# Three blocks of squares summed on VectorE ahead of one matrix product with ones, in an eight-core attention and feed-forward layer

**Profiler page.** How to read it: one execution, slowest core, us unless ns; L and a number is a source line. 1 busy time by engine, 2 the same in 40 slices (tenths; PEclk the granted TensorE clock), 3 DMA queues, 4 the chain that set the end, 5 groups by cost and what they waited for, 6 DMA issues and landing times.

```text
span 3064.0 us, 40214 instructions; the slowest of 8 cores (3034.4 to 3064.0 us)
## 1 busy us (share of the span) xinstructions
PE 2919.2 (95%) x13236; PEld 1327.0 (43%) x13504; DVE 1797.0 (59%) x2571; ACT 914.9 (30%) x1222; POOL 255.4 (8%) x480
## 2 busy tenths in 40 slices
PE   7999999999999998989999999999989998996999
PEld 3454444444444443434444444434434443442444
DVE  7565065766777767735526777667455545346336
ACT  3464342113234341224433434324233101110110
POOL 1000000000000000100000000000000001010000
PEclk9999999999999999999999999999989999998999
DMA  9677588877877779858867778877688887668656
GB/s 210 153 172 190 137 160 183 180 154 153 186 145 150 153 149 219 192 119 174 178 153 154 146 146 155 172 162 143 136 198 198 204 233 149 112 177 219 110 116 173
DMA packets 235338, 506.63 MB, mean 165 GB/s; under 512 B 17664, under 2 KB 115072, under 8 KB 231040
## 3 DMA queue, kind: packets, MB, share of 16 engines
q0 software_dynamic: 68544, 241.20, 49.2%
q1 hardware_dynamic: 157376, 210.41, 21.8%
q10 hardware_dynamic: 9216, 52.43, 5.3%
HBM read 616.17 MB, written 122.68 MB: 241 GB/s over the span
## 4 chain that ended last, share of the span: by engine, by line
PE 76%; DMA 9%; DVE 7%; issue 4%; ACT 2%; DVEq 0%; SPq 0%; ACTq 0%
PE ps L1028 59%; PE ps L959 10%; PE ps L985 5%; DMA ta<-spill_d 2%; DMA att<-ctx_d 2%; DVE ta L1666 2%; ACT att L1207 1%; DMA stg<-part_d 1%; DMA stg<-res_d 1%; DVE att L1602 1%; DMA xr<-part_d 1%; DMA xr<-res_d 1%; DVE att L1605 1%; DMA res_d<-att 1%; PE ps L910 0%
## 5 line engine op out<-in xcount | busy, mean ns | idle before, releaser
L1028 PE MATMUL ps<-ta,wr 128*128 128x512 bf16 x10098 | 2254.8, 383 | 93.4 <-DVE sc L1760 36.9
L1028 PEld LDWEIGHTS ps<-ta,wr 128*128 128x128 bf16 x10304 | 1012.5, 99 | 1329.7 <-issue 142.0
L959 PE MATMUL ps<-wr 128*128 128x512 bf16 x2004 | 444.3, 380 | 22.2 <-DVE stg L1769 15.4
L959 PEld LDWEIGHTS ps<-wr 128*128 128x128 bf16 x2048 | 200.2, 98 | 263.7 <-issue 27.8
L1288 ACT ACTIVATE stg<-ps,cst 128x512 bf16<-128x512 f32 x168 | 114.5, 687 | 524.6 <-DVE ps L1786 271.6
L861 POOL DMA_DIRECT2D wr<-h_t x256 | 136.0, 532 | 1489.8 <-PE ps L1028 1263.4
L1753 DVE TENSOR_TENSOR sc<-ps,sc 128x512 f32<-128x512 f32 x96 | 66.3, 691 | 279.4 <-PE ps L1028 258.0
L1645 DVE SCALAR_TENSOR_TENSOR ta<-ps,cst,sc 128x512 bf16<-128x512 f32 x128 | 92.7, 748 | 185.6 <-ACT sc L1222 114.2
L1794 DVE TENSOR_TENSOR ps<-ps,sc 128x512 f32<-128x512 f32 x96 | 66.9, 697 | 213.3 <-PE ps L1028 212.8
L1278 ACT ACTIVATE sc<-ps 128x512 f32<-128x512 f32 x96 | 56.7, 590 | 438.3 <-PE ps L1028 438.3
L985 PE MATMUL ps<-wr 128*128 128x512 bf16 x753 | 165.3, 379 | 3.1 <-DVE ta L1645 2.4
(11 more groups left out here) (145 smaller groups left out, 1732.7 us busy)
## 6 DMA issues: line engine op xcount, KB each, us to landing
wr<-h_t POOLq DMA_DIRECT2D x256, 512.0 KB, 8.6
wr<-w_t POOLq DMA_DIRECT2D x96, 512.0 KB, 7.1
spill_d<-stg SPq DMA_DIRECT2D x68, 512.0 KB, 10.0
wr<-fw_t POOLq DMA_DIRECT2D x64, 512.0 KB, 7.9
ta<-spill_d ACTq DMA_DIRECT2D x32, 896.0 KB, 13.0
ctx_d<-att SPq DMA_DIRECT2D x32, 512.0 KB, 8.9
att<-ctx_d SPq DMA_DIRECT2D x32, 512.0 KB, 8.4
ctxt_d<-att SPq DMA_DIRECT2D x32, 512.0 KB, 7.4
```

The source lines that it names most:

```text
L959: ins = tensor.matmul(psum[2 * q + which][:, 0:C], ring_w(item, 8 * which + k), xn_mov(s, k, half), start=(k == 0), stop=(k == 7))
L1028: ins = tensor.matmul(psum[bank][:, 0:C], ring_w(item, k), ta(slot, k), start=(start and i == 0), stop=(i == nk - 1), skip_group_check=not ...
```

**Old kernel.**

| | us |
|---|---|
| median of 3 runs (lowest, highest) | 3066.76 (3063.14, 3077.38) |
| the profiled execution | 3065.99 |
| its span, slowest core (core 4) | 3064.0 |
| spans of the 8 cores | 3034.4 to 3064.0 |
| TensorE busy (core 4) | 2919.2 (95%) |
| VectorE busy | 1797.0 (59%) |
| ScalarE busy | 914.9 (30%) |
| granted clock of TensorE, mean of core 4 | 0.981 |

**Computes.**

```python
weighted = magnitude * x
mem_r = jnp.cumsum(weighted * cos_phi, axis=1)
mem_i = jnp.cumsum(weighted * sin_phi, axis=1)
acc_mag = jnp.cumsum(magnitude, axis=1)
inv_sqrt = 1.0 / jnp.sqrt(acc_mag + 1e-08)
mr = mem_r * inv_sqrt
mi = mem_i * inv_sqrt
...
retrieved_r = mr * cq + mi * sq
retrieved_i = mi * cq - mr * sq
context = jnp.concatenate([x * cos_phi, x * sin_phi, retrieved_r, retrieved_i], axis=-1)
mu = jnp.mean(context, axis=-1, keepdims=True)
var = jnp.mean((context - mu) ** 2, axis=-1, keepdims=True)
h = (context - mu) / jnp.sqrt(var + 1e-05) * ln_g + ln_b
h = jax.nn.gelu(jnp.einsum('bsf,gf->bsg', h, W1) + b1, approximate=False)
out = jnp.einsum('bsg,dg->bsd', h, W2) + b2
```

**Change tried.** VectorE adds the two halves of M_SQM to M_SQX, in place, at the end of `midc`, and signals a new semaphore `v_sq`. TensorE's `mid_sum` waits for `v_sq` in place of `a_sqm` and sends only M_SQX through the matrix of ones. The squares on ScalarE stay as they are. The partial sums are rounded to bf16 once more each.

```diff
+    v_sq = sem("v_sq")
...
         def mid_sum(n):
             c, b = n // 8, n % 8
             tensor.wait_ge(v_sum, n + 1)
-            tensor.wait_ge(a_sqm, n + 1)
+            tensor.wait_ge(v_sq, n + 1)
...
             tensor.matmul(psum[6][:, 0:C], ONES, ab(M_SUM), start=(b == 0), stop=(b == 7))
-            tensor.matmul(psum[7][:, 0:C], ONES, ab(M_SQX), start=(b == 0), stop=False)
-            tensor.matmul(psum[7][:, 0:C], ONES, ab(M_SQM), start=False, stop=False)
-            tensor.matmul(psum[7][:, 0:C], ONES, ab(M_SQM + 256), start=False, stop=(b == 7)).then_inc(p_sum, 1)
+            tensor.matmul(psum[7][:, 0:C], ONES, ab(M_SQX), start=(b == 0), stop=(b == 7)
+                          ).then_inc(p_sum, 1)
...
             vector.tensor_tensor(out=ab(M_SUM), in0=t1, in1=t2, op=ALU.add).then_inc(v_sum, 1)
+            vector.wait_ge(a_sqm, n + 1)
+            n1 = tick(vector.tensor_tensor(out=ab(M_SQX), in0=ab(M_SQX), in1=ab(M_SQM), op=ALU.add))
+            after(n1)
+            vector.tensor_tensor(out=ab(M_SQX), in0=ab(M_SQX), in1=ab(M_SQM + 256), op=ALU.add).then_inc(v_sq, 1)
```

**Effect.** Run time stayed within half a per cent, down by 0.35%.

| | us |
|---|---|
| changed kernel, median of 10 | 3058.85 |
| kernel before, median of 10 | 3067.89 |
| ratio of the two, 95% interval | 0.9965 (0.9951 to 0.9979) |
| that ratio in us | -10.7 (-15.0 to -6.4) |
| profiled execution and its span (slowest core, core 7) | 3054.79, 3052.9 |

The medians hold runs of every kind; the ratio leaves disturbed runs out. The change makes the kernel a little faster, less than 0.5%. In a second comparison the same kernel gave 0.9962 (0.9945 to 0.9978). The forecast was 3059.6 us, or 7.2 us less.

A forecast was written before the change was run, and what follows sets the result against it. TensorE, 96% busy in the recurrence, was taken to bound the kernel. Matmuls removed save 12.5 us, exposed additions cost 5.3, so 7.2 us less: 3059.6 us (chance 0.60), own range 3055 to 3064, whole range 3050 to 3076.

The forecast's parts named there:

- What goes: TensorE's ones product: two matmuls fewer per unit, 0.43 us each unit, 13.8 us in all, 12.5 on the path.
- The three hidden sums: Units 0, 14 and 26: TensorE's saved 0.43 us is lost waiting for a transfer; all three counted would add 1.3.
- What comes: VectorE, end of midc: two additions delay u3 by 0.86 us per unit, bounds 0.67 and 1.23.
- The hidden units: Units 0, 2, 6, 20, 30: 0.93 us spare before TensorE needs u3, so the 0.86 us step is just hidden.
- Unit 10: At unit 10 the spare time before TensorE needs u3 is 0.73 us, so 0.13 us of the delay shows.
- The six units without cover: Units 12, 14, 15, 16, 24, 27: no spare time, so each shows the full 0.86 us, 5.2 us together.
- Unit 14: Chain from u3 over the output row to the 21.06 us load and start of fw: the full 0.86 us shows.
- The sum: Whole kernel: 12.5 us saved less 5.3 us exposed gives 7.2 us less, 3059.6 us by the median.
- Full gain: Rival: u3 is never really late and all 64 matmuls count, -13.8 us, 3053.0 us; chance 0.12.
- VectorE pacing the recurrence: Rival: matmuls removed save nothing, as TensorE waits longer for u3; +5.3 us, 3072.1 us; chance 0.13.
- The clock: Rival: longer waits at units 15, 16, 24 lower TensorE's clock, 1.68 us each; -2.2 in all, 3064.6 us; chance 0.15.

The follow-up runs named there:

- drop_only: The kernel before with the two ones matmuls per unit removed and no additions put in; ratio 0.9959 to the kernel before, -12.6 us.
- adds_doubled: The changed kernel with two more additions of the same shape into scratch in each unit; ratio 1.0030 to the kernel before, +9.2 us.
- late_at_14: The changed kernel with eight more additions into scratch at unit 14 alone; executed once, in 3050.22 us.
- adds_only: The changed kernel's additions and wait for v_sq, with all ones matmuls kept as in the kernel before; ratio 1.0012 to the kernel before, +3.7 us.
- all_sums_behind_u3: The changed kernel with all five additions of a unit's end moved behind u3 and c22; ratio 0.9935 to the kernel before, -19.9 us.

**Why the prediction was right, and where a step missed.**

*What goes.* Right: 0.43 us per unit, in every plain distance and alone in drop_only. The three hidden sums: their total of 1.3 us could be neither confirmed nor refuted; drop_only gave 13.7 of 13.8 over the recurrence, with an error of about 2.

*What comes.* Right: 0.34 + 0.52 + 0.34, and +0.86 to +0.87 beside units 12, 24 and 27. The Trainium skill (VectorE: DVE Perf Modes, "The DRAIN you can't avoid") has a semaphore between two operations cost nothing extra, as measured there with eight copies. By that the step would be 0.67 us. The rows from 1322.97 on and the waits that grew by 0.86 differ, so the measurement decides. For that case the prediction names a gain of 8.7 us in one place and of 8.5 in another; its own terms give 8.5 (12.5 - 4.0).

*The hidden units.* Right, with 0.07 us to spare at units 0, 2, 6, 20 and 30; adds_doubled showed the edge. Unit 10 was wrong by 0.13 us: its u3 had started 0.19 us late in a pause that the changed kernel has elsewhere, so its spare time was that of the others.

*The six units without cover.* Three of them right: 12, 24 and 27. The prediction says that VectorE works without a break up to u3; at units 15 and 16 it had stood idle 0.46 us inside `midc`, 0.35 more than elsewhere, and that went. So at unit 16 the longest wait grew by 0.53, near 0.86 - 0.35, and only on the cores that wait there at all. Unit 15 gave 0.41: the same 0.51, less 0.10 that lies between the last addition's start and the ones product (0.68 us before, 1327.16 to 1327.84; 0.58 now, 1323.83 to 1324.41).

Unit 24 has its 0.87 by two pauses that cancel, one in the stretch before (ahead of L1794 at 1885.81) and one in the changed kernel's (ahead of L1569 at 1887.19); in late_at_14, where neither stands there, the wait is 0.94 and not 1.29.

Unit 14 is the step that failed: the 0.86 us reached the issue of the load, and not its landing. The prediction read the chain of waits as if the load took its time from its issue. The term was 0.86 and should have been about nothing.

*The sum.* -7.2 was forecast and -10.7 (-15.0 to -6.4) measured. Replacing unit 14's 0.86, unit 15's excess of 0.45, unit 16's of 0.33 and unit 10's 0.13 gives -9.0, and -10.3 with the three sums counted. The two traces say -9.7 and -11.7, with errors of about 2. So the exposed cost was put 1.8 us too high. The time itself can't tell: its interval holds the -7.2, the -9.0 and the full gain of -13.8. What tells them apart are the distances and waits.

*The rivals.* Full gain is out by the waits that grew. VectorE pacing the recurrence is out by adds_only.

The clock was right in kind and too dear. Beside unit 27 the wait of 2.29 us was followed by 32 matmuls in 8.75 us before (granted clock 0.80 from 2034.4 to 2043) and in 7.07 in drop_only, the one of 3.15 by 9.89 in the changed kernel and by 7.07 in adds_only (clock 1.00). So one length is followed by either, and one pair of rows can't price it. Over all cores the share does rise: a stretch of 8 us or more from the wait's end to the ones product, where 6.9 is usual, came on none of 8 cores behind 0.83 us (all_sums_behind_u3), on 7 of 24 behind 2.29, on 18 of 32 behind 3.15 and on all 8 behind 4.21 (adds_doubled). At 1.7 us each that makes an estimated 0.5 us at unit 27. At unit 24 none came behind 1.29, and at unit 16 one, on core 3 of the changed kernel, behind 2.11. The forecast's sum had put this term at nothing.

**What to carry to other kernels.**

Work moved from the busiest engine to a less busy one is paid only where that engine's next product is already awaited, so count the units with their spare time, not the busy shares. Place matters more than amount: behind the operation that TensorE waits for, the same additions no longer lengthened its waits at units 12, 24 and 27, and with three more that had always stood there the waits at 12 and 27 became 1.46 us shorter than before the change. In exchange TensorE waited once, 1.3 to 1.5 us, for the moved sum. Before a wait is priced, look for idle time ahead of it that belongs to the place in the instruction stream: it moves when instructions are added. A transfer on the chain of waits isn't a fixed length; where the DMA engines' share is at 1, its issue can move without its end.

**What the hardware showed that was not expected.**

VectorE pauses about 0.35 us inside `midc` at places that are multiples of 128 records of its stream apart, in every trace and on every core; adding instructions shifts which unit has the pause. A load issued later landed no later: up to the row that waits for it `xr<-res_d` took 18.6 us when issued 7.8 us ahead of `w3`'s last product, 15.3 us when issued 5.4 ahead, and 11.2 us when issued 4.8 ahead, in the mean of 8 cores. Distances inside a stage repeat to about 0.02 us over the cores, so that 0.2 us of a cause can be read there, while the whole kernel's time tells only some 5 us.
